# Top-64 attention: key ranks added up by TensorE, first contests ahead of the scores, contest rounds in two halves

### What is the reference?

```python
q = _sparsify_last_dim_topk(proj(wq), feature_keep)   # feature_keep = ceil(8 * 64 / 512) = 1
k = _sparsify_last_dim_topk(proj(wk), feature_keep)   # one feature of each head of 8 is kept
v = _sparsify_last_dim_topk(proj(wv), feature_keep)
scores = jnp.einsum('bhqd,bhkd->bhqk', q, k) / math.sqrt(HEAD_DIM)
scores = jnp.where(causal[None, None], neg_inf, scores)
topk_vals, topk_idx = jax.lax.top_k(scores, k_keep)    # k_keep = 64
sparse_scores = _scatter_last(jnp.full_like(scores, neg_inf), topk_idx, topk_vals)
attn = jax.nn.softmax(sparse_scores, axis=-1)
out = jnp.einsum('bhqk,bhkd->bhqd', attn, v)
```

### What was edited?

The ranks are no longer summed by the comparing instruction (`accum_out`): the comparisons are written out in 16 bits, and matmuls add them up into rows. The rows of the keys, which the scores need, are made once for all groups ahead of the ranks. A head's 8 features lie side by side in `qkv`, and ScalarE writes the absolute values. For the first group, the contests come first, in two sets of four banks, then `before`, `seen` and the scores, where before the scores stood between the contests. `seen` loses the matmul that adds the mask of late queries; the eviction multiplies by the mask, and VectorE makes all of them. `before` sums each block once and VectorE adds the sums of earlier blocks. ScalarE takes the reciprocal as the exponential of minus the logarithm. In every contest round TensorE waits for ScalarE's last eviction and fills its two banks, then waits for VectorE's and fills the other two. `k_order`, `k_against` and `won_before` have one buffer each, where they had two.

```diff
--- before.py
+++ after.py
@@ tensor engine @@
-                for i in range(H // 2):
-                    for x, used in enumerate(("dc", "ac")):
-                        if i >= 2:
-                            t.wait_ge(s[used], TB * (i - 1))
-                        h = i + x * H // 2
-                        t.matmul(ps[2 * x + i % 2][:, :], heads[:, h:h + 1].broadcast_to([P, P]), kt[:, :],
-                                 start=True, stop=True).then_inc(s["kr"], 1)
+                for m in range(NG):
...
+                    t.matmul(ps[4 + m % 2][:, :], sel[:, m, HD:HD + P], kt[:, :], start=True, stop=True).then_inc(s["kfp"], 1)
+
+                def spread_keys(m, i):
...
+                        t.wait_ge(s["ca" if i < 2 else "cd"], TB * (2 * (m - 1) + i % 2 + 1))
+                    r = slice(R * i, R * i + HD)
+                    t.matmul(ps[i][:, :], all_one[r, :], kf[r, m, :], start=True, stop=True).then_inc(s["kr"], 1)
+
+                def add_beaten(m, x):
...
+                    t.wait_ge(s["ca"], TB * (2 * m + x + 1))
+                    t.wait_ge(s["cd"], TB * (2 * m + x + 1))
+                    for c in range(TB):
+                        for i in (x, x + 2):
+                            ins = t.matmul(ps[4 + m % 2][R * i:R * i + R, :], to_first, beats[:, i, c, :], start=False,
+                                           stop=(x == 1 and c == TB - 1), skip_group_check=True)
+                    ins.then_inc(s["ra" if x == 0 else "rb"], 1)
...
                     for x in range(2):
-                        bank = ps[base + x]
-                        t.matmul(bank[:, :], identh, late[:, None, :].broadcast_to([P, TB, P]), start=True, stop=False, skip_group_check=True)
                         for c in range(TB):
                             at = slice(c * P, (c + 1) * P)
-                            ins = t.matmul(bank[:, at], k2[r, m % 2, 0, at], qw[r, m % 2, x, at], start=False,
+                            ins = t.matmul(ps[2 * (i % 2) + x][:, at], k2[r, 0, at], qw[r, m % 2, x, at], start=(c == 0),
                                            stop=(c == TB - 1), skip_group_check=True)
...
                 def contest(m, x, j):
 
                     n = 2 * TB * m + TB * x + j
-                    if x == 0 and j == 0:
-                        t.wait_ge(s["ea"], 2 * m + 2)
-                        t.wait_ge(s["ed"], 2 * m + 2)
-                    else:
-                        t.wait_ge(s["wa"], n)
-                        t.wait_ge(s["wd"], n)
-                    for i in range(G):
-                        r = slice(R * i, R * i + R)
-                        ins = t.matmul(ps[i][:, :], k1[r, m % 2, j * P:(j + 1) * P], k2[r, m % 2, x, :], start=True, stop=True)
-                    ins.then_inc(s["dp"], 1)
+                    base = 4 * (n % 2) if m == 0 else 0
...
+                    for half, evicted, done in ((0, "wa", "dp"), (1, "wd", "dq")):
+                        if m >= 1:
+                            t.wait_ge(s[evicted], n)
+                        elif n >= 2:
+                            t.wait_ge(s[evicted], n - 1)
+                        for i in (2 * half, 2 * half + 1):
+                            r = slice(R * i, R * i + R)
+                            ins = t.matmul(ps[base + i][:, :], k1[r, j * P:(j + 1) * P], k2[r, x, :], start=True, stop=True)
+                        ins.then_inc(s[done], 1)
...
-                    for T in range(1, TB):
-                        for j in range(T):
-                            for x in range(2):
-                                for i in range(G):
-                                    h = G * m + i
-                                    ins = t.matmul(ps[T - 1][R * i:R * i + R, :], ko_flat[:, (j * H + h) * R + HD * (1 - x):(j * H + h + 1) * R + HD * (1 - x)],
-                                                   won[:, h // 2 % 3, h % 2, x, j, :], start=(j == 0 and x == 0),
-                                                   stop=(j == T - 1 and x == 1), skip_group_check=True)
+                    for j in range(TB - 1):
+                        for x in range(2):
+                            for i in range(G):
+                                h = G * m + i
+                                at = (j * H + h) * R + HD * (1 - x)
+                                ins = t.matmul(ps[j][R * i:R * i + R, :], ko_flat[:, at:at + R], won[:, h // 2 % 3, h % 2, x, j, :],
+                                               start=(x == 0), stop=(x == 1), skip_group_check=True)
                         ins.then_inc(s["cp"], 1)
...
-                for part in range(3):
+                for part in range(2):
                     front(0, part)
+                for n in range(2 * TB):
+                    contest(0, n // TB, n % TB)
+                before(0)
                 for i in range(G):
                     seen(0, i)
-                for n in range(2 * TB):
-                    contest(0, n // TB, n % TB)
-                    if n % 2:
-                        score(0, n // 2)
-                before(0)
+                for jt in range(TB):
+                    score(0, jt)
+                    if jt == 0:
+                        front(0, 2)
@@ scalar engine @@
+                a.preload_act_table_set("natural_log_exp_and_others")
                 for c in range(TB):
                     a.wait_ge(s["pj"], c + 1)
+                    a.activation(ab[:, c, :], ps[c][:, 0:3 * P], ACT.Abs)
                     a.activation(qkv[:, c, :], ps[c][:, 0:3 * P], ACT.Copy).then_inc(s["pje"], 1)
...
-                        a.activation(junk[:, 1, c % 2, :], ps[2 + i % 2][:, :], ACT.Sign, scale=-1.0,
-                                     bias=kap[:, c, h:h + 1], accum_out=rk[:, c, h:h + 1]).then_inc(s["ac"], 1)
+                            a.activation(beats[:, i, c, :], ps[i][:, :], ACT.Sign, bias=kap[:, 1, c, h:h + 1])\
+                                .then_inc(s["ca"], 1)
...
+                def invert(m):
+                    a.wait_ge(s["wg"], m + 1)
+                    a.activation(ot[:, m, :], ps[0][:, :], ACT.Ln).then_inc(s["lz"], 1)
+                    a.wait_ge(s["lz"], m + 1)
+                    a.activation(ot[:, m, :], ot[:, m, :], ACT.Exp, scale=-1.0).then_inc(s["rz"], 1)
@@ vector engine @@
-                    grouped = lambda x: x.rearrange("p (g f h) -> p g h f", f=HD, h=H)
+                    grouped = lambda x: x.rearrange("p (g h f) -> p g h f", f=HD, h=H)
...
-                    chain(v.scalar_tensor_tensor(out=ab[:, c % 2, :], in0=qkv[:, c, :], scalar=-1.0, in1=qkv[:, c, :],
-                                                 op0=ALU.mult, op1=ALU.max))
...
-                        v.scalar_tensor_tensor(out=junk[:, 0, c % 2, :], in0=ps[i % 2][:, :], scalar=kap[:, c, i:i + 1],
-                                               in1=one16[:, :], op0=ALU.is_lt, op1=ALU.mult,
-                                               accum_out=rk[:, c, i:i + 1]).then_inc(s["dc"], 1)
+                        v.tensor_scalar(beats[:, i, c, :], ps[i][:, :], kap[:, 0, c, h:h + 1], None, ALU.is_gt)\
+                            .then_inc(s["cd"], 1)
...
+                        v.tensor_tensor(k1[:, :], ps[0][:, :], rank[:, m, :], ALU.mult).then_inc(s["k1e"], 1)
...
-                    v.tensor_scalar(ee[:, p % 3, i % 2, :, :], bank2(2), 0.0, 1.0 / 1024, ALU.max, ALU.mult).then_inc(s["ed"], 1)
+                    by_block = lambda x: x.rearrange("p x (c n) -> p (x c) n", c=TB)
+                    v.scalar_tensor_tensor(out=by_block(ee[:, p % 3, i % 2, :, :]), in0=by_block(bank2(2 * (i % 2))),
+                                           scalar=1.0 / 1024, in1=upto[:, None, :].broadcast_to([P, 2 * TB, P]),
+                                           op0=ALU.mult, op1=ALU.mult).then_inc(s["ed"], 1)
...
+                def before(m):
...
+                    for j in range(1, TB - 1):
...
+                        v.tensor_tensor(ct[:, j, :], ps[j][:, :], ct[:, j - 1, :], ALU.add).then_inc(s["ctd"], 1)
+
                 def divide(m):
                     v.wait_ge(s["wg"], m + 1)
-                    v.reciprocal(ot[:, m, :], ps[0][:, :]).then_inc(s["rz"], 1)
                     v.wait_ge(s["rz"], m + 1)
                     v.tensor_tensor(ot[:, m, :], ps[3][:, :], ot[:, m, :], ALU.mult).then_inc(s["no"], 1)
```

More of the change, by code:

```diff
@@ L1633, in sparse_attention @@
     X, XT, ps = w.X, w.XT, w.ps
-    W, Wo, desc, heads = (env.w["sa_" + n] for n in ("w", "wo", "desc", "heads"))
+    W, Wo, desc = (env.w["sa_" + n] for n in ("w", "wo", "desc"))
     ident16, mask = (env.sa_counting[:, i, :] for i in range(2))
[L1636 to L1639, removed]
+    upto, ones, identh = (env.sa_half[:, x * P:(x + 1) * P] for x in range(3))
+    to_against = lambda x: env.sa_half[:, (3 + x) * P:(4 + x) * P]
+    fixed, to_first = env.sa_half[0:1, 5 * P:6 * P], env.sa_half[:, 6 * P:6 * P + R]
+    sel, col, all_one = env.w["sa_sel"], env.w["sa_cols"], env.w["sa_ones"]
```

(106 more changed lines are left out.)

251 lines of the change are left out of this document (130 added, 121 removed).

### Where does the old version spend its time?

The page is one execution under the profiler, slowest core; times in us unless marked ns, Lnnn a source line. Parts: engine busy times, 40 slices in busy tenths (PEclk is TensorE's granted clock), DMA queues, the critical chain, the costliest instruction groups (busy, mean ns, idle before and its releaser), DMA issues. The chain is left out here.

```text
span 4297.8 us, 46693 instructions
## 1 busy us (share of the span) xinstructions
PE 3323.8 (77%) x17220; PEld 1645.6 (38%) x17220; DVE 2589.1 (60%) x3923; ACT 1509.4 (35%) x2373; POOL 989.0 (23%) x585
## 2 busy tenths in 40 slices
PE   5888888888677896686797686797686796686796
PEld 1222222222255564344344344344344344344344
DVE  2888888888877333546444646544646544646544
ACT  3445544445232332313432313432313432312532
POOL 1666666666500000112000112100111100111100
PEclk7889888888766898787676796766796666796767
DMA  1000000000000002000000100000100000100000
GB/s 46 1 1 11 1 1 11 1 1 1 2 2 3 23 20 89 24 1 1 1 1 35 48 1 1 1 1 22 61 1 1 1 1 5 78 1 1 1 1 11
DMA packets 21974, 54.78 MB, mean 13 GB/s; under 512 B 7630, under 2 KB 13105, under 8 KB 19710
## 3 DMA queue, kind: packets, MB, share of 16 engines
q1 hardware_dynamic: 21758, 51.91, 3.3%
HBM read 50.85 MB, written 1.05 MB: 12 GB/s over the span
## 5 line engine op out<-in xcount | busy, mean ns | idle before, releaser
L238 POOL TENSOR_TENSOR mamba_states<-mamba_states,mamba_c_of_state 128x1024 f32<-128x1024 f32 x256 | 601.3, 2353 | 393.0 <-DVE mamba_states L203 393.0
L203 DVE TENSOR_TENSOR_SCAN mamba_states<-mamba_da,bank 128x1024 f32<-128x1024 f32 x256 | 584.7, 2284 | 7.9
L285 ACT ACTIVATE mamba_da<-bank 128x1022 f32<-128x1022 f32 x256 | 261.5, 1022 | 571.0 <-PE bank L392 456.3
L380 PE MATMUL bank<-mamba_dtu,mamba_selectors 32*128 32x512 f32 x1024 | 379.6, 745 | 56.4 <-DVE mamba_states L203 56.4
L165 DVE TENSOR_TENSOR bank<-bank,mamba_b_of_state 128x1024 f32<-128x1024 f32 x256 | 311.6, 1217 | 152.9 <-PE bank L380 152.0
L392 PE MATMUL bank<-mamba_dt,mamba_a_of_state 32*128 32x512 f32 x1024 | 380.3, 739 | 3.6 <-ACT mamba_da L285 3.6
L801 POOL MEMSET x3context_t_three_times<- 128x9 f32 x4 | 0.4, 105 | 926.2 <-POOLq L2187 926.2
L2147 DVE TENSOR_SCALAR sa_won<-bank 128x1024 f16<-128x1024 f32 x128 | 156.5, 1222 | 76.2 <-PE bank L1801 76.2
L380 PEld LDWEIGHTS bank<-mamba_dtu,mamba_selectors 32*128 32x128 f32 x1024 | 103.4, 210 | 218.2 <-DVE mamba_states L203 116.8
L2155 DVE SCALAR_TENSOR_TENSOR sa_exp<-bank,sa_exp 128x1024 f32<-128x1024 f32 (+3 forms) x128 | 105.0, 820 | 122.4 <-PE bank L1856 122.4
L1980 ACT ACTIVATE sa_exp<-bank 128x1024 f32<-128x1024 f32 (+3 forms) x128 | 90.0, 703 | 246.2 <-PE bank L1832 245.6
(11 more groups left out here) (477 smaller groups left out, 6992.4 us busy)
## 6 DMA issues: line engine op xcount, KB each, us to landing
lt_decay<-in_lt_decay SPq DMA_DIRECT2D x4, 4096.0 KB, 15.7
gm_w<-in_gm_w SPq DMA_DIRECT2D x8, 1024.0 KB, 5.8
moe_w<-in_moe_w SPq DMA_DIRECT2D x18, 256.0 KB, 2.8
lt_wq<-in_lt_wq SPq DMA_DIRECT2D x4, 1024.0 KB, 18.3
mamba_w_x_and_taps<-in_mamba_taps SPq DMA_DIRECT2D x4, 640.0 KB, 4.0
lt_rope<-in_lt_rope SPq DMA_DIRECT2D x4, 512.0 KB, 16.3
lt_wo<-in_lt_wo SPq DMA_DIRECT2D x4, 512.0 KB, 20.5
mamba_w<-in_mamba_w SPq DMA_DIRECT2D x4, 404.0 KB, 4.3
```

The source lines that it names most:

```text
L203: v.tensor_tensor_scan(hs[:, g % RH, :, :].rearrange("p f s -> p (f s)"), dA[:, g % RD, :, :].rearrange("p f s -> p (f s)"), psU(g).rearra ...
L238: p.tensor_tensor(h, h, Cn[:, task % 2, None, :].broadcast_to([P, 2, S]), ALU.mult).then_inc(s["m_hc"], 1)
L285: a.activation(dA[:, i % RD, :, 1:S], psA[:, :, 1:S], ACT.Exp).then_inc(s["m_da"], 1)
L380: ins = t.matmul(psU(i)[:, j, :], sU[rows, q, :], dtu[rows, k % 2, f, :], start=True, stop=True)
```

### How long did it take before?

| | before |
|---|---|
| median of 3 runs | 4304.98 us (4301.59 to 4307.78) |
| time of the profiled execution | 4299.63 us |
| its span | 4297.8 us |
| PE busy | 3323.8 us (77%) |
| DVE busy | 2589.1 us (60%) |
| ACT busy | 1509.4 us (35%) |
| granted TensorE clock, mean | 0.775 |
| contest evictions of VectorE, L2147 | 128 of 1222 ns |
| contest evictions of ScalarE, L1967 | 128 of 1022 ns |
| VectorE reciprocals, L2160 | 16 of 3357 ns |

### What was predicted before the run?

The prediction took TensorE to bound the stage from the first value on, with one engine at a time working before that. Its terms, 19 + 8 + 6 + 2 = 35 us a batch, 140 us in all, gave 4165 us, range 4100 to 4230 us.

### Did it help?

Change in run time: -2.8%.

The kernel with the change takes 4182.44 us (median of 4 runs, 4180.83 to 4188.01) against 4306.11 us before (4 runs): a ratio of 0.9717, 95% interval 0.9700 to 0.9734. That is 124 us less, 31 us for each of the four batches.

The account below looks back on a forecast made before the run.

Parts of the forecast that it names:

- TensorE bounds the later groups: From the first value on, TensorE bounds the stage, busy 19.89 of 20 us in a stretch of that part.
- the reciprocal: At the end of a batch, VectorE's last reciprocal, 3.36 us, becomes two steps of ScalarE: 2 us less.
- the contest's halves: In later contest rounds, the two halves bring little, since VectorE's half keeps its own round trip.
- the ranks: The rank phase stays near even: compares get cheaper, TensorE's sums are added beside them.
- TensorE's removed work: Matmuls taken from three later groups: 9.7, 7.0 and 4.7 us a batch, of which 19 us were counted.
- late masks: Mask matmuls of the seen matmuls, removed from TensorE's work: 12.9 us for each batch.
- half of the sums: Sums over won contests on TensorE: half of them removed, 9.4 of 18.9 us for each batch.
- key rows: TensorE's 6.2 us of key rows for each batch move ahead of the ranks.
- The sparsifying: VectorE's steps over contiguous instead of strided heads, absolute values and key sums: 8 us a batch less in all.
- The way to the first select: From the last comparison to the first select, 39 us expected instead of 45.6 us, so 6 us less.
- The rounds of the first group: First group's contests, no longer waiting for GpSimd's side counts: a round falls from about 2.0 us to VectorE's 1.22 us.
- strongest way to end slower: Ranks: low-clock TensorE exceeds 22 us of comparing, first group's scores lie bare; about 20 us a batch, about 4325 us; slower 0.04.

### Why was the prediction right, and which terms were mis-sized?

The time (4182 us for 4165 predicted) lay in the range, and the change is faster as forecast. That TensorE bounds the later groups was right. But the sum came out near partly by luck: the reciprocal and the contest's halves brought far more than forecast, the ranks lost 12 us a batch that stood at nothing, and single effects overlap.

*The main cause of the outcome.* It was forecast that TensorE's removed work is the main term, 19 us a batch, and that the reciprocal's move from VectorE to ScalarE brings 2 us at the end of a batch. Both parts are the cause, and the small one is the larger. Taken alone into the kernel before, the reciprocal's move gave 68 of the 124 us; taken back out of the changed kernel it cost 85 us, 21 us a batch. The forecast priced only the last reciprocal's duration (3.36 us against 0.60 and 0.63 us). The missed step is that TensorE waits for the division in the midst of the stage, 1.6 us ahead of the first front of each of the last two groups and 0.5 us for the select behind it. Behind that wait the granted clock falls to 0.50, for 6 to 14 us in the kernel before and 10 us in the changed kernel with VectorE's reciprocal. With the reciprocal on VectorE and the wait filled with spare matmuls, the clock stayed at 1.00 there, and 35 us of the 85 came back. The other 50 us were not split further; each of the four divisions of a batch is 2.1 us longer with VectorE's step, which is at most 34 us of them.

The wait is not all that lowers the clock. Between the first and the second division the kernel before has a mean clock of 0.70, so about 31 of its 51.6 us are at the lower level (an estimate from that mean), and the fall behind the wait is the smaller part of them. The changed kernel, without the wait, still has 0.79.

*TensorE's removed work* (late masks, half of the sums, key rows): 19 us a batch were forecast, all of it in the three later groups. Put back together into the changed kernel they cost 74 us, 18.6 us a batch. The size came out, but not the place: 15.1 us lie in the stretches of groups 0 to 2, which hold the fronts and contests of the three later groups, 0.4 us in that of group 3, and 3.1 us ahead of the first select, where the first group's own masks and sums stand and where the forecast had put nothing for them. Half of the sums was priced at 9.4 us; their busy time fell by 7.9 us, from 18.9 to 11.0.

*The contest's halves:* "bring little" was forecast, as VectorE keeps its own round trip. With one wait for each whole round in the changed kernel it took 4209.5 us, 27 us more. The round trip stayed VectorE's, but became shorter: idle between two evictions fell from 0.84 to 0.49 us. The clock differs too in those rows (0.50 against 0.93 and 1.00), so how much of this is the shorter set and how much the clock isn't shown.

*The sparsifying:* 8 us were forecast. The traces show 8.4 us less up to the kept feature: 8.8 us by VectorE's steps, among them those of 0.79 us over strided heads that now take 0.56 us over contiguous elements, and 0.4 us more ahead of them, since ScalarE now writes the absolute values first. The load of ScalarE's table costs nothing here. It takes 1.28 us, but ends 0.41 us before ScalarE's first step, which waits for TensorE's bank and starts 3.4 us behind the normalised tokens in both kernels:

```profile
...
1995.94 1.28 ACT L1974 ACT_TABLE_LOAD   x1 [0.74 <-PEq L1624]
1997.63 0.49 ACT L1977 ACTIVATE sa_abs<-bank 128x384 f32<-128x384 f32 x1 [0.41 <-PE bank L1702]
...
```

The Trainium skill, "ScalarE: Activation LUTs", section "Table sets: the hidden batching unit", says that exponential and logarithm share one set and so need one load. The trace agrees: this load is the only one in the stage, and none stands between the logarithm at 2138.90 us and the exponential at 2139.53 us.

*The way to the first select:* from the last comparison, 6 us less were forecast. The traces show 46.2 us before and 37.9 us after, 8.3 us less, 3.1 of which belong to TensorE's removed work. The rounds of the first group fell from 2.0 us or more to 1.1 us (eight evictions in 9.14 us), as forecast (1.22 us).

*The ranks:* "near even" was forecast; they take 12.0 us more (29.6 us before, 41.6 us after). This is the step that the forecast had wrong by the most after the reciprocal. Its strongest way to end slower named the main mechanism, and here it happened in part: TensorE at its lower clock can't spread keys and add comparisons as fast as the two engines compare. It was busy 19.0 of 19 us at a clock of 0.50, and the comparisons took 31.3 us from first to last in place of 21.6 us. With the keys spread in one 16-bit pass, their lower bits left out, they took 25.6 us, the phase fell to 35.2 us and the kernel to 4151 us. The other 2.3 us lie ahead of the first comparison. The forecast counted the key rows as removed from the later groups (4.7 us) and put nothing where they went: TensorE now makes them for 4.50 us ahead of the first spread, and VectorE stands idle for 4.65 us until its first comparison.

*What doesn't add up.* The parts taken back one at a time cost 18.6, 6.8 and 21.3 us a batch; with the 8.4 us of the sparsifying and 5.2 us of the new order (8.3 less 3.1), less the 12.0 us of the ranks, that makes 48 us, where 31.8 us were measured. So each part alone is worth more than its share of all. That a low clock which either of two parts would bring is counted twice would fit: from the first to the second division the mean clock is 0.79 in the changed kernel, 0.71 with TensorE's old work put back and 0.72 with the reciprocal on VectorE. No run took both back together, so this is not shown. A second piece is seen in group 0, which gained 0.3 us only: its first 16 us run at 0.52 after the change, where the first 11 us of before ran at 1.00. Why the clock is low there was not tried. The start of group 0 in the changed kernel:

```profile
2092.00:2108.00 16.00, 16.00 (x85) 8.19 (x83) 4.26 (x5) 5.11 (x9) 0.00 (x0) 0.52 0.00 1
```

And in the kernel before:

```profile
2093.00:2104.00 11.00, 11.00 (x99) 6.05 (x97) 6.38 (x9) 5.00 (x8) 0.00 (x0) 1.00 0.01 1
```

Both rows show TensorE without a gap, and differ in its clock. So the clock is low in stretches without any wait too.

### What carries over to other kernels?

Where TensorE bounds a stretch, look for its short waits on other engines and read the granted clock behind each: filling the two waits of 1.6 us in each of four batches brought 35 us here, 4.4 us for each wait. Read the mean clock of the whole stretch as well, since it can fall again later, as it did here. A slow step of another engine that ends such a wait is worth moving, though that engine is idle most of the time. And where work is handed from comparing engines to TensorE, price it at the lower clock: 4 us a half group at 0.50, against four comparisons of VectorE that start 0.67 us apart, 2.7 us, made up most of the 12 us that the ranks lost. Work that is moved out of a full stretch has to be priced at its new place too, as the key rows show.

### What did the runs show of the hardware that was not expected?

- VectorE's reciprocal of 128x512 f32 from a bank took 3.36 us, ScalarE's logarithm and exponential of the same 0.60 and 0.63 us.
- A tensor_tensor and a tensor_reduce over 128x384 f32 in SBUF took 0.80 and 0.79 us where neighbours lay 64 bytes apart, 0.56 and 0.55 us where they were adjacent.
- Behind a wait of TensorE of 1.60 us and one of 0.48 us, 10 us ran at a granted clock of 0.50; with eight spare matmuls in place of the first wait, the clock stayed at 1.00 for about 12 us, and the mean of the stretch of 44 to 48 us rose only from 0.72 to 0.73.
- TensorE without any gap ran at 0.50 for 19 us (spreads of 8 rows in f32, sums into 32 columns) and at 0.52 for 16 us.
